# Dense projections of a graph network: weights multiplied together ahead of the nodes, two node tiles to a transpose, products on the two row halves of the TensorE array, groups written out and run ahead

**Trace summary.** How to read it: one execution, slowest core, us unless ns; L and a number is a source line. 1 busy time by engine, 2 the same in 40 slices (tenths; PEclk the granted TensorE clock), 3 DMA queues, 4 the chain that set the end, 5 groups by cost and what they waited for, 6 DMA issues and landing times. The chain is left out here.

```text
span 19095.1 us, 359029 instructions
## 1 busy us (share of the span) xinstructions
PE 12487.0 (65%) x80127; PEld 9630.4 (50%) x80128; DVE 13169.5 (69%) x30834; ACT 7233.3 (38%) x19056; POOL 11352.9 (59%) x11773
## 2 busy tenths in 40 slices
PE   3543337589998377775777757777587777753333
PEld 2322225456666266664666646666356666433332
DVE  4877778567776688887888878888555555543334
ACT  0111118345555266663666636666331111310000
POOL 0477760067776177773777737777027777047775
PEclk7555555577777555555655555555786666865555
DMA  5233334233334222222222222222672222841112
GB/s 192 62 94 93 94 83 115 61 90 102 103 103 92 52 58 58 58 58 46 58 58 58 58 46 58 58 58 58 240 270 53 53 53 51 337 156 26 26 26 47
DMA packets 1474194, 1652.50 MB, mean 87 GB/s; under 512 B 976447, under 2 KB 1080911, under 8 KB 1442001
## 3 DMA queue, kind: packets, MB, share of 16 engines
q1 hardware_dynamic: 1062709, 1057.28, 18.7%
q0 software_dynamic: 404480, 528.97, 14.0%
q10 hardware_dynamic: 6912, 65.18, 0.8%
HBM read 1028.20 MB, written 626.36 MB: 87 GB/s over the span
## 5 line engine op out<-in xcount | busy, mean ns | idle before, releaser
L1728 POOL DMA_INDIRECT gat_from_src<-gat_src_dram,gat_src_at x4992 | 4825.8, 967 | 2417.3 <-issue 1520.7
L2168 POOL DMA_INDIRECT rel_from_src<-typed_dram,rel_src_at x3328 | 3177.5, 955 | 2386.3 <-ACT rel_src_at L2182 1373.6
L1274 POOL DMA_INDIRECT all_node<-hyp_dst_dram,hyp_src_at x1768 | 1725.7, 976 | 1622.6 <-ACT hyp_src_at L1292 1084.7
L2298 PE MATMUL rel_ps_sum<-all_node,rel_msg 128*64 128x128 f32 x6656 | 1514.3, 403 | 1685.4 <-DVEq L2260 1656.2
L1945 PE MATMUL gat_ps_sum<-all_node,gat_msg 128*80 128x128 f32 x9984 | 2268.0, 420 | 42.1 <-DVE gat_msg L1841 7.5
L2298 PEld LDWEIGHTS rel_ps_sum<-all_node,rel_msg 128*64 128x64 f32 x6656 | 1211.3, 210 | 1936.6 <-DVEq L2260 1513.2
L1945 PEld LDWEIGHTS gat_ps_sum<-all_node,gat_msg 128*80 128x80 f32 x9984 | 2058.3, 251 | 102.3 <-issue 43.3
L776 POOL DMA_INDIRECT bucket_dram<-all_node,order_index x1664 | 1617.6, 972 | 530.8 <-issue 505.9
L1889 DVE TENSOR_TENSOR gat_sums<-gat_sums,gat_ps_sum 80x128 f32 x4992 | 1393.2, 279 | 381.3 <-DVE gat_sums L1889 212.5
L1851 DVE TENSOR_TENSOR_SCAN gat_ps_log<-gat_masks,gat_top,gat_ps_log 8x1024 f32<-8x1024 bf16 x624 | 1462.0, 2343 | 228.3 <-DVE gat_sums L1889 219.6
L1923 PE MATMUL gat_ps_log<-all_ident,gat_leaky 128*8 128x128 f32 x4992 | 1069.9, 387 | 727.0 <-DVE gat_leaky L1836 727.0
(11 more groups left out here) (445 smaller groups left out, 27294.7 us busy)
## 6 DMA issues: line engine op xcount, KB each, us to landing
typed_dram<-typed_res SPq DMA_DIRECT2D x200, 2144.0 KB
gat_relrow<-in_rows_dram SPq DMA_DIRECT2D x624, 256.0 KB
all_node<-gcn_table_dram SPq DMA_DIRECT2D x1664, 48.0 KB
gat_from_src<-gat_src_dram,gat_src_at POOLq DMA_INDIRECT x4992
bucket_dram<-by_dst_zero ACTq DMA_DIRECT2D x48, 1326.0 KB
gsum_rec<-bucket_dram SPq DMA_DIRECT2D x221, 288.0 KB
all_node<-lo_rows_dram SPq DMA_DIRECT2D x221, 256.0 KB
rel_table<-inv_count_dram SPq DMA_DIRECT2D x1664, 32.5 KB
```

Source lines behind the costliest of these rows:

```text
L1274: nc.gpsimd.indirect_dma_start(from_dst[:, q, k, :], None, g.hyp_dst[:, :], bass.IndirectOffsetOnAxis(ap=src_at[:, q, k:k + 1], axis=0)).t ...
L1728: nc.gpsimd.indirect_dma_start(from_src[:, q, k, :], None, g.gat_src[:, :], bass.IndirectOffsetOnAxis(ap=src_at[:, q, k:k + 1], axis=0)).t ...
L2168: nc.gpsimd.indirect_dma_start(from_src[:, q, k, :], None, g.typed[:, :], bass.IndirectOffsetOnAxis(ap=src_at[:, q, k:k + 1], axis=0)).the ...
L2298: last = nc.tensor.matmul(ps_sum[0:D, k, :], msg[:, q % 2, k, :], member[:, q, k, :], start=True, stop=True)
```

**Timings so far.**

- time, median of 3 runs: 19079.15 us (19072.6 to 19079.55)
- span of the profiled execution: 19095.1 us
- `gcn_in`, from its first transfer to the next phase's first work: 300.7 to 406.2 us
- `hyp_in`, likewise: 3603.3 to 3872.5 us
- first `gat_in`, likewise: 6439.9 to 6550.9 us
- PE, DVE, ACT, POOL busy over the span: 65%, 69%, 38%, 59%

**Computes.**

```python
transformed = node_features @ kernel                      # layer 0: 64 x 64
...
h = logmap0(x) @ W + b                                    # layer 1: 64 x 64, then a bias
feat = jnp.concatenate([h[row], h[col], in_edge], -1)
a = jax.nn.silu(feat @ w1 + b1)                           # w1[0:64] meets h[row], w1[64:128] meets h[col]
...
h = (x @ W).reshape(N, H, C)                              # layer 2, three times over: 64 x 64
alpha_s = jnp.einsum('nhc,hc->nh', h, a_src)
alpha_d = jnp.einsum('nhc,hc->nh', h, a_dst)
```

**Patch.**

`project` is written anew, and two small things follow from it elsewhere.

- Two tiles go through one transpose: `stage` is taken 128 columns at a time, so one transpose of 128 by 128 puts the features of one tile on partitions 0 to 63 and those of the other on 64 to 127. There are 2 transposes a group, and the copy to `ft` is 128 partitions by 256. ACT makes it now, not DVE.
- The weights lie twice in SBUF, on partitions 0 to 63 and 64 to 127. The 4 products of a group alternate between the two row halves of the array, and the two halves write different PSUM banks.
- `hyp_in` multiplies weights first: `W @ w1[0:64]` and `W @ w1[64:128]` are made once, by a transpose and a product on PE. Each tile then has one product with 192 columns of weights; `psh` and `hid` are gone. The bias goes to `h` as a DVE addition in every group, and to `b1` once, as `g.hyp_bias`, which the later edge phase reads.
- `gat_in` folds `a_src` and `a_dst` into 16 more weight columns once, by a multiplication and a reduction on DVE. Each product streams 80 columns, and the two DVE operations a group are gone.
- No hardware loop: the 25 groups are written out. ACT stages two groups ahead; `stage` and `ft` are three deep, `res` four, `psr` three. DVE interleaves the split of group t with that of group t-1.
- `gcn_in` no longer stores `res` itself; only the parts are read later.

```diff
+    cols = 3 * D if mix else D + 2 * H if dots else D
+    RES, BANKS = 4, 3
...
             @block.scalar
-                def head(t, s, i):
-                    act.wait_ge(turned, free2(t))
-                    nc.scalar.activation(stage[:, s, :, :], g.node[:, ds(t * G, G), 0:D], ACT.Copy).then_inc(staged, 1)
...
-                skewed(act, head, tail, groups)
+                keep_rows(0)
+                keep_rows(1)
+                for t in range(groups + 1):
+                    if t + 2 < groups:
+                        keep_rows(t + 2)
+                    if t < groups:
+                        act.wait_ge(turned, t + 1)
+                        if t >= 3:
+                            act.wait_ge(made, t - 2)
+                        nc.scalar.activation(ft[:, t % 3, :], psf[t % 2], ACT.Copy).then_inc(turned_c, 1)
+                    if t >= 1:
+                        u = t - 1
+                        act.wait_ge(made, u + 1)
+                        if u >= RES:
+                            act.wait_ge(put[u % RES], 16 * puts * (u // RES))
+                            act.wait_ge(done, u - RES + 1)
+                        nc.scalar.activation(res[:, u % RES, :, :].rearrange("p (i b) c -> p b i c", b=2),
+                                             products_of(u % BANKS), ACT.Copy).then_inc(made_c, 1)
             @block.vector
+                    chain(v.tensor_tensor(tmp[:, :, :], w[:, 0:D].unsqueeze(1).broadcast_to([P, 2, D]), av[:, :, :],
+                                          ALU.mult))
+                    v.tensor_reduce(w[:, D:D + 2 * H], tmp[:, :, :].rearrange("p a (h c) -> p (a h) c", h=H), AX.X,
+                                    ALU.add).then_inc(weighed, 1)
...
+                for t in range(groups + 2):
+                    for step, u in ((with_bias, t), (part0, t), (rest1, t - 1), (rest0, t), (part2, t - 1), (part1, t),
+                                    (told, t - 1)):
+                        if 0 <= u < groups:
+                            step(u)
             @block.tensor
+                pe.wait_ge(w_in, 16 * loads)
+                if mix:
+                    nc.tensor.transpose(psr[0][0:D, 0, 0:D], first[:, :], g.ident[0:D, 0:D]).then_inc(mixed, 1)
...
+                for t in range(groups + 1):
+                    if t < groups:
+                        if t >= 2:
+                            pe.wait_ge(turned_c, t - 1)
+                        pe.wait_ge(staged, t + 1)
+                        for i in range(half):
+                            last = nc.tensor.transpose(psf[t % 2][:, i * P:(i + 1) * P],
+                                                       stage[:, t % 3, i * P:(i + 1) * P], g.ident[:, :])
+                        last.then_inc(turned, 1)
+                    if t >= 1:
+                        u = t - 1
+                        pe.wait_ge(turned_c, u + 1)
+                        if u >= BANKS:
+                            pe.wait_ge(made_c, u - BANKS + 1)
+                        for i in range(half):
+                            for b in range(2):
+                                lane = slice(b * D, (b + 1) * D)
+                                last = nc.tensor.matmul(product_of(u % BANKS, b)[:, i, :],
+                                                        ft[lane, u % 3, i * P:(i + 1) * P], w[lane, :], start=True,
+                                                        stop=True)
+                        last.then_inc(made, 1)
```

More of the change, by code:

```diff
@@ L427, in _, with __init__, __call__, after @@
                 power(nc, g, act, asked, given, 1, stat[:, 1, :])
-def project(nc, g, name, weights, stores, first=None, dots=None, split=None, split_cols=slice(D + H, D + 2 * H),
+class Steps:
+    def __init__(self, eng, sem):
+        self.eng, self.sem, self.n = eng, sem, 0
+    def __call__(self, ins):
+        self.n += 1
+        ins.then_inc(self.sem, 1)
+        return self.n
+    def after(self, n):
+        self.eng.wait_ge(self.sem, n)
+def project(nc, g, name, weight, stores=(), mix=None, dots=None, split=None, split_cols=slice(D + H, D + 2 * H),
@@ L458, in project @@
[L458 to L463, removed]
+        parts = ph.sb("parts", [P, RES, G, 3, wide], BF16) if split is not None else None
@@ new lines, in project @@
+        rest = ph.sb("rest", [P, 2, G, wide])
+        w = ph.sb("w", [P, cols])
+        stage = ph.sb("stage", [P, 3, G * D])
+        ft = ph.sb("ft", [P, 3, half * P])
+        res = ph.sb("res", [P, RES, G, cols])
+        psf = [ph.ps(f"psf{s}", [P, 512])[:, 0:half * P] for s in range(2)]
+        psr = [ph.ps(f"psr{s}", [P, 2, 512]) for s in range(BANKS)]
+        loads = 2 + (2 if dots else 0) + (7 if mix else 0)
+        if dots:
+            av, tmp = ph.sb("av", [P, 2, D]), ph.sb("tmp", [P, 2, D])
@@ L466, in _ @@
             def _(sp):
[L467 to L473, removed]
+                for n in range(2):
+                    sp.dma_start(w[n * D:(n + 1) * D, own], weight).then_inc(w_in, 16)
+                if mix:
+                    sp.dma_start(first[:, :], weight).then_inc(w_in, 16)
+                    for n in range(4):
+                        sp.dma_start(second[:, n, :], w1[n // 2 * D:(n // 2 + 1) * D, :]).then_inc(w_in, 16)
+                    sp.dma_start(b_col[:, :], bias.unsqueeze(1)).then_inc(w_in, 16)
+                    sp.dma_start(b_row[:, :], bias.partition_broadcast(P)).then_inc(w_in, 16)
+                    for n in range(2):
+                        sp.dma_start(b1[n * D:(n + 1) * D, :], bias1.unsqueeze(1)).then_inc(biased, 16)
                 if dots:
@@ new lines, in part0, with rest0, part1 @@
+                def part0(t):
+                    if split is not None and t >= RES:
+                        dve.wait_ge(put[t % RES], 16 * puts * (t // RES))
+                    last[t, 0] = split_step(v.tensor_copy(part_of(t, 0), value_of(t)))
+                def rest0(t):
+                    split_step.after(last[t, 0])
+                    last[t, 1] = split_step(v.tensor_tensor(rest[:, t % 2], value_of(t), part_of(t, 0), ALU.subtract))
+                def part1(t):
+                    split_step.after(last[t, 1])
+                    last[t, 2] = split_step(v.tensor_copy(part_of(t, 1), rest[:, t % 2]))
@@ L2412, in gnn_kernel @@
             g.here = own.sb("here", [P, NT, 3, 2 * D], BF16)
+            g.hyp_bias = own.sb("hyp_bias", [P, 1])
             sum_gcn(nc, g)
```

188 lines of the change are left out of this document (82 added, 106 removed).

**Outcome.** New time over old: 0.9778, so faster.

The changed kernel takes 18655.83 us, the median of 4 runs (18651.46 to 18656.17), against 19079.35 for the kernel before on the same chip: a ratio of 0.9778, 95% interval 0.9764 to 0.9792. That is 423.5 us less. The forecast was 18684, so it is faster than forecast by 28 us.

A forecast was written before the change was run, and what follows sets the result against it. Each projection was held by one chain through staging, transposes, products and copy. Gains of 49.1 (`gcn_in`), 188.9 (`hyp_in`) and 157.2 us (three `gat_in`), together 395, gave 18700, less 16 for the median: 18684 us; range 18635 to 18790.

The forecast's parts named there:

- The bound: Projections, about 708 us of the span: one chain through staging, transposes, products and copy; no engine full.
- The sum: PE's time a group: 1.7 us in `gcn_in` and `gat_in`, 2.4 in `hyp_in`.
- The step that halves work at once: PE in `gcn_in` and `gat_in`: both row halves load at once, product records 0.11 us apart instead of 0.22.
- The 0.1 for hops: `gat_in`: a little added to PE's 1.7 us a group where engines hand over, making a period of 1.8.
- I leave it at 1.86: DVE in `gcn_in`: five dependent split steps take 1.86 us a group, with no credit for interleaving; this set the period.
- Both of its equal bounds: `hyp_in`: PE at 2.4 us a group and DVE at 2.35, giving a period of 2.4.
- the clock's rise: Rival, chance 0.06: TensorE granted 2.4 GHz, `gat_in` at 1.5 us a group, `gcn_in` and `hyp_in` staying with DVE; 18662 us.
- Drain: PE between whole array and halves: 0.35 us each way; a full drain would cost 0.42, 5 us less gain.
- The sum 1.2 to 1.25 us: ACT's staging and two copies a group in `gcn_in` and `gat_in`: together 1.2 us, covered by PE and DVE.
- Stores and start: `gat_in` result buffer held period p + 4.2 us; `hyp_in` first copy some 15 us in; `gcn_in` start costed at nothing.
- A wait in every group, as the rival had it: Rival, chance 0.02: written-out groups each wait for code; beyond 3.5 us a group the kernel is slower, 19120 us.
- The signs: Expected profile: DVE never idle in `gcn_in`; first to last copy 45 us in `gcn_in`, 58 in `hyp_in`, 43 in `gat_in`.

The follow-up runs named there:

- no_ahead: Changed kernel with ACT staging one group ahead instead of two, and `stage`, `ft` and `psr` two deep: 18803.3 us.
- two_res: Changed kernel with two buffers for the results in place of four: 18948.33 us.
- one_half: Changed kernel with all four products of a group on row half 0, so half of the results are those of the wrong tile: 18796.13 us.
- steps_in_row: Changed kernel with DVE doing the five steps of one group's split directly one behind the other, not interleaved: 18676.9 us.
- full_rows: Changed kernel with two whole-array products a group on block-diagonal weights in `gcn_in` and `gat_in`, no row halves: 18644.21 us.
- full_rows_six: `full_rows` with six buffers for results in place of four: 18633.96 us.
- the faster versions above: `full_rows`, `full_rows_six`, and the latter with an earlier start of each phase, which took 18617.06 us.

**Why the prediction held, point by point.**

- **The bound.** That only the projections change, and that a chain held them, was right: the phases account for the whole difference, and `no_ahead` and `two_res` take back 134 and 263 us of it (sums of phases).
- **PE.** The sum was 1.7 us a group in `gat_in` and, at 1.2 GHz, 2.4 in `hyp_in`; measured 1.69 and 2.2. The step that halves work at once is shown by `one_half`. The 0.1 for hops, which made 1.8 of 1.7, was not there: 72 intervals of 1.66 are 10 us less.
- **DVE, mis-sized.** "I leave it at 1.86" was wrong: interleaved, DVE needs less than PE's 1.63 to 1.67 in `gcn_in`, 5.5 us of error. `steps_in_row` shows that five steps in a row do take 1.86, and that a group of them would have taken 2.10: the term left out 0.23 between groups, and counted nothing for the new order, which outweighs it.
- **`hyp_in`, mis-sized most.** 2.4 us a group against 1.77: 15 us. Both of its equal bounds were too high, DVE's by interleaving and PE's by the clock. I had set the clock's rise aside as a rival that leaves `hyp_in` with DVE, and gave it 0.06. It was right that DVE's time follows next (1.69 us), but not at 2.35. The three terms make 31 us; the phases gained 30 more than the 395 of the forecast. The clock rose in `hyp_in` alone, and in none of the `gat_in`, where the rival expected it to pay.
- **Drain.** The rule (the Trainium skill, TensorEngine Tiling (Array Packing), Key Properties) that a change of tiling mode drains the array speaks against the change. The sum had the 0.35 us on either side of the products, and that came true. What the prediction didn't see is that products on the whole array, with no change of mode, would be cheaper still. `full_rows` agrees with the rule: without the changes the 0.35 us become 0.213, and a group gets 0.20 us shorter. Whether the drain is a full one stays open, since the ends of TensorE's records are modelled.
- **ACT.** The sum 1.2 to 1.25 us overstates it: in `full_rows_six` the median interval in `gat_in` is 1.03 to 1.16, since ACT's records overlap (0.41 long, the next starts 0.31 behind).
- **Stores and start.** Right in kind; p + 3.6 to p + 3.8 for p + 4.2, and the first copy of `hyp_in` 13.9 us in, not 15.1. The first copy of `gcn_in` came 6.1 us in, against 5.2: not quite nothing.
- **Code waits.** A wait in every group, as the rival had it, is not there: the written-out groups follow each other at PE's pace. But one interval stands out in each `gat_in` of the changed kernel, the twelfth, of 1.85 to 2.09 us against 1.69, and 1.0 to 1.1 us ahead of its start a packet of 16 KB moved on the queue that carries instructions. There the next interval is shorter by about as much; in the faster versions above only by a part of it. The prediction had no term for one such wait a phase.
- **The signs.** DVE was to have no idle time in `gcn_in`, and has some in every group. First to last copy of results took 39.2, 42.4 and 39.8 us in `gcn_in`, `hyp_in` and the first `gat_in`, where 45, 58 and 43 were given.

**What to carry to other kernels.**

Measure how far apart the starts of dependent records are in the order that will run, before calling an engine the bound: on DVE a group took 1.4 us with two chains interleaved (the interval of `gcn_in` in `full_rows_six` where DVE binds) and 2.10 with one chain behind the other. When a chain is broken up, count for each buffer how long it is held against depth times period; the depth that suffices at 1.7 us a group fails at 1.1. And if two small products can be one on the whole array with zeros beside, try that against row halves: here the whole array took the columns of both halves one behind the other and was still faster.

**What was unexpected of the hardware.**

- The two row halves worked side by side in both orders tried: pairs of records 6 to 14 ns apart, every 0.213 us.
- Needless columns shortened a phase by up to 7.3 us (55.1 to 47.8): TensorE went from 1.2 to 2.4 GHz, where it had stayed at 1.2 through all 25 groups. What makes it rise is left open.
- From the whole array to a row half the load of the stationary operand didn't run ahead: it began 0.349 us behind the start of the last transpose's record, and 0.002 where the array stayed whole.
- PEclk of a stretch can read 1.00 while the records keep the distances of 1.2 GHz (`gcn_in` after), because the trace has no clock record there.
